# An expert's two weight matrices in one transfer of 1 MB per block, in place of two of 512 KB

**Profiler page.** One profiled execution on the slowest core, in us unless ns is written; L12 is line 12 of the kernel. 1 busy time (PEld: TensorE's weight loads), 2 busy tenths in 40 slices (PEclk: granted clock), 3 DMA queues, 4 the chain that ended last, 5 costly groups with the idle time before them and its releaser, 6 DMA issues.

```text
span 1053.7 us, 21889 instructions
## 1 busy us (share of the span) xinstructions
PE 931.2 (88%) x8413; PEld 640.1 (61%) x8413; DVE 685.7 (65%) x1564; ACT 207.4 (20%) x297; POOL 385.5 (37%) x438
## 2 busy tenths in 40 slices
PE   1266899999999999999996499979987999997998
PEld 1256556666666666666644377767765874445887
DVE  7878756677676766776533788868886654104654
ACT  4810001011010101010001532222362211002332
POOL 2377556667667666766300322212033200000000
PEclk9977989999999999999997599989997999998999
DMA  8699988888888989888602899989832201003311
GB/s 223 237 323 357 418 299 295 268 304 296 294 285 294 311 260 303 299 289 273 212 21 89 258 316 322 316 333 301 281 128 82 79 33 47 1 0 121 117 60 40
DMA packets 62196, 231.43 MB, mean 220 GB/s; under 512 B 11013, under 2 KB 11553, under 8 KB 60813
## 3 DMA queue, kind: packets, MB, share of 16 engines
q0 software_dynamic: 30496, 142.35, 39.9%
q1 hardware_dynamic: 28589, 82.54, 23.1%
q10 hardware_dynamic: 3008, 5.13, 1.3%
HBM read 209.14 MB, written 20.84 MB: 218 GB/s over the span
## 4 chain that ended last, share of the span: by engine, by line
PE 77%; DMA 10%; DVE 6%; ACT 3%; issue 2%; POOL 1%; DVEq 0%; SPq 0%; POOLq 0%
PE ps L819 27%; PE ps L799 10%; PE ps L1059 8%; DMA mid<-in_f_w 6%; PE ps L959 5%; PE ps L1083 4%; PE ps L1098 4%; PE ps L970 4%; PE ps L802 3%; PE ps L1027 3%; DMA mid<-xs_d,src_i 3%; PE ps L1035 3%; PE ps L801 3%; PE ps L928 1%; ACT big L659 1%
## 5 line engine op out<-in xcount | busy, mean ns | idle before, releaser
L819 PE MATMUL ps<-big 128*128 128x512 f32 (+1 forms) x640 | 296.8, 608 | 1.8 <-DVE big L1293 1.7
L477 POOL DMA_INDIRECT mid<-xs_d,src_i x216 | 210.4, 974 | 144.4 <-PE ps L802 58.9
L1291 DVE TENSOR_TENSOR big<-ps,big 128x192 f32 x324 | 115.7, 357 | 133.9 <-PE ps L802 104.6
L819 PEld LDWEIGHTS ps<-big 128*128 128x128 f32 (+1 forms) x640 | 115.4, 190 | 123.6 <-issue 120.9
L799 PE MATMUL ps<-cb,mid 128*128 128x96 bf16 x1728 | 133.0, 208 | 22.6 <-DMA mid<-xs_d,src_i 13.6
L799 PEld LDWEIGHTS ps<-cb,mid 128*128 128x128 bf16 x1728 | 110.3, 97 | 48.3 <-issue 26.8
L801 PE MATMUL ps<-cb,mid 128*128 128x48 bf16 x864 | 127.0, 188 | 0.0
L477 POOL DMA_INDIRECT big<-xs_d,src_i x108 | 104.8, 971 | 56.8 <-PE ps L802 28.9
L802 PE MATMUL ps<-cb,mid 128*128 128x48 bf16 x864 | 125.4, 185 | 0.0
L1293 DVE TENSOR_TENSOR big<-ps,big 128x192 f32 x324 | 116.0, 358 | 11.2
L519 POOL DMA_INDIRECT big<-xn_d,tok_i x35 | 39.3, 1122 | 176.5 <-PE ps L947 107.0
(11 more groups left out here) (268 smaller groups left out, 1368.7 us busy)
## 6 DMA issues: line engine op xcount, KB each, us to landing
mid<-in_f_w SPq DMA_DIRECT2D x86, 512.0 KB, 5.2
ye_d<-mid SPq DMA_DIRECT2D x35, 256.0 KB, 5.5
big<-in_bases SPq DMA_DIRECT2D x8, 1024.0 KB, 9.2
mid<-xs_d,src_i POOLq DMA_INDIRECT x216, 4.8
big<-et_d SPq DMA_DIRECT2D x12, 216.0 KB, 6.1
mid<-in_x SPq DMA_DIRECT2D x3, 768.0 KB, 9.6
big<-in_x SPq DMA_DIRECT2D x9, 256.0 KB, 6.8
x_d<-big ACTq DMA_DIRECT2D x9, 256.0 KB, 4.8
```

The costliest lines, as they stand in the source:

```text
L477: pool.indirect_dma_start(edge_rows(c).rearrange("p s f -> p (s f)"), None, xs_d, bass.IndirectOffsetOnAxis(src_i[:, c:c + 1], 0)).then_in ...
L819: ins = MM(bank[0:rows(t), :], slot3(t)[:, k * NBASE + base, 0:rows(t)], bases_s[base][:, k, :], start=base + k == 0, stop=base == NBASE - ...
L1291: V.tensor_tensor(a, both[:, 0], a, ALU.add).then_inc(S["half_done"], 1)
```

**Timings so far.**

| | us |
|---|---|
| median of 3 runs | 1052.17 (1050.98 to 1053.3) |
| the profiled execution, its own time | 1055.2 |
| its span in the profile | 1053.7 |
| TensorE matmul busy | 931.2 (88%) |
| VectorE busy | 685.7 (65%) |
| ScalarE busy | 207.4 (20%) |
| GpSimd busy | 385.5 (37%) |
| DMA moved | 231.43 MB, mean 220 GB/s |
| stage of the 35 blocks, first up to last down | 597.4 to about 776 |

**Task.**

```python
def _L0_ffn_ref(x, w_gating, w1, w2):        # w1 (16, 512, 256), w2 (16, 256, 512)
    dispatch, combine, loss = top2_gating(x, w_gating)
    expert_inputs = jnp.einsum('bnd,bnec->ebcd', x, dispatch)
    hidden = jax.nn.relu(jnp.einsum('ebcd,edh->ebch', expert_inputs, w1))
    expert_outputs = jnp.einsum('ebch,ehd->ebcd', hidden, w2)
    return jnp.einsum('ebcd,bnec->bnd', expert_outputs, combine)

x = x + _L0_gnn_ref(_layernorm(x), bases, w_comp, h_bias, edge_weight1, src, dst, edge_type_32)
x = x + _L0_ffn_ref(_layernorm(x)[None], L0_ffn_w_gating, L0_ffn_w1, L0_ffn_w2)[0]
x = x + _L1_gnn_ref(_layernorm(x), wc, wn, bias, edge_index)
x = x + _L1_ffn_ref(_layernorm(x)[None], expert_weights, expert_indices, w1, w2)[0]
```

**Modification.** The host lays the two matrices of an expert side by side in each partition (8 KB per partition in DRAM, where there were 4 KB in each of two arrays). A block's two matrices get one buffer of 2048 elements per partition, three such buffers in the same memory, and one transfer of 1 MB loads it. That transfer waits for `down` of the block that used the buffer before; the earlier issue of the first matrix after `up` is gone. The semaphore counts are adapted.

```diff
 def matrices(name):
-    return 32 * ((NBLK + 2 - BLOCK_IN.index(name)) // 3) if name in BLOCK_IN else 0
+    return 16 * ((NBLK + 2 - BLOCK_IN.index(name)) // 3) if name in BLOCK_IN else 0
...
-        w1r = [m(at, 1024).rearrange("p (k h) -> p k h", k=NF) for at in (0, 1024, 6400)]
-        w2r = [m(at, 1024).rearrange("p (k f) -> p k f", k=2) for at in (2048, 3072, 7424)]
+        w12r = [m(at, 2048) for at in (0, 2048, 6400)]
+        w1r = [w[:, 0:1024].rearrange("p (k h) -> p k h", k=NF) for w in w12r]
+        w2r = [w[:, 1024:2048].rearrange("p (k f) -> p k f", k=2) for w in w12r]
...
-            def first_matrix(b):
+            def block_matrices(b):
 
                 experts[b] = block_expert(b)
-                sp.dma_start(w1r[b % 3], f0_w1[ds(experts[b], 1)].rearrange("o p (k h) -> p (o k) h", k=NF)).then_inc(S[BLOCK_IN[b % 3]], 16)
-
-            def second_matrix(b):
-
-                sp.dma_start(w2r[b % 3], f0_w2[ds(experts[b], 1)].rearrange("o p (k f) -> p (o k) f", k=2)).then_inc(S[BLOCK_IN[b % 3]], 16)
+                sp.dma_start(w12r[b % 3], f0_w12[ds(experts[b], 1)].rearrange("o p w -> p (o w)")).then_inc(S[BLOCK_IN[b % 3]], 16)
 
             for b in range(3):
-                first_matrix(b)
-                second_matrix(b)
-            sp.wait_ge(S["up"], 1)
-            first_matrix(3)
+                block_matrices(b)
             for b in range(NBLK):
-                if b + 4 < NBLK:
-                    sp.wait_ge(S["up"], b + 2)
-                    first_matrix(b + 4)
                 if b + 3 < NBLK:
                     sp.wait_ge(S["down"], b + 1)
-                    second_matrix(b + 3)
+                    block_matrices(b + 3)
                 sp.wait_ge(S["y_out"], b + 1)
                 sp.dma_start(ye_d[b * P:(b + 1) * P, :], ysb[:, b % 2]).then_inc(S[f"y_st{b % 2}"], 16)
...
             def up(b):
 
-                pe.wait_ge(S[BLOCK_IN[b % 3]], 32 * (b // 3 + 1))
+                pe.wait_ge(S[BLOCK_IN[b % 3]], 16 * (b // 3 + 1))
...
-        "w_gating": a["L0_ffn_w_gating"], "f0_w1": by_partition(a["L0_ffn_w1"]), "f0_w2": by_partition(a["L0_ffn_w2"]),
+        "w_gating": a["L0_ffn_w_gating"], "f0_w12": np.concatenate([by_partition(a["L0_ffn_w1"]), by_partition(a["L0_ffn_w2"])], axis=-1),
```

More of the change, by code:

```diff
@@ L119, in cols, with build @@
     return min(P, W - t * P)
-def build(nc, x, src_cols, dst_cols, wgt_cols, etype, dst_rows, bases, w_comp, h_bias, w_gating, f0_w1, f0_w2,
+def build(nc, x, src_cols, dst_cols, wgt_cols, etype, dst_rows, bases, w_comp, h_bias, w_gating, f0_w12,
           wc, wn, g1_bias, x_weights, x_indices, f1_w1, f1_w2, out):
```

**Estimate beforehand.** TensorE and the transfers were taken to bound each other in the expert stage: 6.3 + 4.3 = 10.6 us per two blocks, 0.35 us more per block, 11 us over 32 reloaded blocks, giving 1062 us, 8 in 10 between 1050 and 1079.

**Outcome.** New time over old: 1.027, so slower.

The changed kernel takes 1081.8 us (median of 10 runs, 1076.08 to 1085.41) against 1052.08 us for the kernel before in the same runs: 29.7 us longer, ratio 1.027, 95% interval 1.0246 to 1.0293. The forecast was 1062 us, with 8 chances in 10 for 1050 to 1079.

The account below looks back on a forecast made before the run.

Parts of the forecast that it names:

- The direction: Whole kernel: slower at 0.73, the same at 0.12, faster at 0.15; predicted 1062 us.
- a loop over two blocks: Expert stage: down product frees a buffer, load lands, up product starts; two blocks take the landing time plus 4.3 us.
- what follows the stage moves along: After the expert stage: a serial chain on TensorE follows, so the end moves by the same amount, 11 us.
- the landing time of the 1 MB: Expert stage, load issued behind the down product: 6.3 us as an estimate, between 5.5 and about 6.7 us at most.
- the landing of a 512 KB half: Expert stage before the change: 5.46 us, standing behind another 512 KB asked for earlier.
- 1.24 us, from one pair: SyncE's queue before: first matrix of block b+4 asked for this much ahead of the second of b+3.
- The other side: Expert-stage loads: no unneeded half ahead and longer rows, landing about 5.2 us, chain waits gone, 1046 us; faster had 0.15.

**Why the prediction was right in its direction and wrong in its size.**

The main cause: with three buffers, a load that goes out only when the down product frees its buffer is on the chain of waits with its whole 1 MB. Before, the expert's first matrix was asked for a block earlier, and only 512 KB of the block were left to ask for behind the down product. TensorE's waits for the experts' matrices rose from 9.2 to 34.8 us. With the kernel before changed only so that the first matrix too is asked for behind the down product, still as two transfers of 512 KB, it took 1075.8 us, 23.8 of the 29.7 us that the change cost. In the changed layout, giving the first half its early issue back took 1055.9 us in place of 1081.8. One 1 MB transfer per block, but with a fourth buffer, took 1043.2 us.

**The direction and the mechanism held.** The prediction said that TensorE and the transfers bind each other in a loop over two blocks, that two blocks take the landing time plus 4.3 us, and that the change lengthens the landing on that loop. The trace after shows the loop: 7.36 us of landing, then 4.26 us from the up product's start to the end of the next down product. It holds for six of the twelve turns; the other six run over a third block before TensorE waits on the chain again, and before the change only four of nine turns were over two blocks. It also said that what follows the stage moves along: the stage grew from 180.05 to 213.64 us in the profiles, and what follows it took 276.25 us both times.

**The step that failed: the landing time of the 1 MB was mis-sized.** The prediction took 6.3 us for it, 6.7 us at most, and reckoned 0.35 us more per block, 11 us in all. (Its own two times per block, 5.3 and 5.0 us, differ by 0.3.) On the chain it took 7.69 us in the mean of 13. The error lies in the reading of the trace before, in two parts. It took the landing of a 512 KB half as 5.46 us, the row it quoted; over the ten waits on that chain the mean is 6.29 us (5.61, 5.57, 5.46, 5.66, 5.97, 6.53, 9.32, 6.66, 6.68, 5.44). And it took 1.24 us, from one pair, as the time by which the other half in the queue, the first one of the next block, was asked for ahead, and then counted only part of it, on the thought that this start might be lost in the queue anyway. Over the same ten pairs it is 1.55 us in the mean (1.18 to 1.74). So before, 1 MB in two halves (of two blocks) was in 6.29 + 1.55 = 7.84 us after the first of them was asked for; after, 1 MB of one block was in 7.69 us after its issue. The sum of landing and head start, which the prediction took as the upper bound (6.7 us), was the likely case, and with the means of the trace before it would have come out near what was measured.

**A term was missing.** The expert's number is read into a SyncE register before a block's first transfer. Before, that stood ahead of the first half, off the chain; after, it stands between the down product and the issue, 0.44 us per turn of the loop. With the read put ahead of the wait the kernel took 1077.2 us, 4.6 us less, a difference that lies within the spread of the two measurements. The kernel with two late halves had the read on the chain as well.

**The sum with the measured terms.** Two blocks: 0.44 + 7.69 + 4.26 = 12.4 us, 6.2 each; measured from the first reload to the last, 6.25 us. Before: 0.02 + 6.29 + 4.26 = 10.6 us, 5.3 each; measured 5.18, since not every block of before waited. That 6.2 comes so near is in part luck, as half of the turns take three blocks: the two kinds took 6.0 and 6.5 us per block. The measured difference, 1.07 us a block over 31 intervals, is 33 us, as the stage of the profiles grew by 33.6; the medians of the kernels differ by 29.7.

**A part that was not thought of: TensorE's own work got 7.9 us longer.** It did the same 1162 matmuls of the stage in 178.40 us busy, against 170.48. Where it waits longest, the granted clock falls afterwards; in the kernel after:

```profile
715.00:726.00 11.00, 5.58 (x41) 4.07 (x39) 6.47 (x10) 2.53 (x5) 2.40 (x2) 0.97 1.01 394
726.00:733.00 7.00, 6.85 (x26) 5.36 (x27) 2.58 (x4) 0.38 (x1) 0.00 (x0) 0.57 0.54 221
733.00:740.00 7.00, 6.70 (x54) 5.41 (x53) 5.74 (x10) 2.63 (x5) 2.20 (x2) 1.00 0.74 232
```

TensorE was busy for 5.58 of 11 us, and in the next 7 us the granted clock was 0.57 of full, mostly the level of 1.2 GHz; it worked through 26 matmuls there and through 54 in the 7 us behind. The kernel before has this once, at the loads of the graph layer's weights (granted 0.64 from 705 to 713 us); the kernel after also shows 0.93 in 620 to 640 and 0.91 in 760 to 780 us, where the kernel before was at 1.00 in both. In all, TensorE was busy at the lower level for 16.1 us of this stage after (in 619.4 to 622.8, 704.8 to 708.2, 725.3 to 732.1 and 776.5 to 779.9 us) and for 5.1 us before (703.9 to 710.8). At half speed that costs (16.1 - 5.1) / 2 = 5.5 us more, an estimate from these rows. The rest, 2.4 us, is near what the up products show: in the chain the sixteen matmuls of one take 2.05 us after a wait and 1.79 us without one, and there are 12 waits more (22 against 10), 3.1 us by the same kind of estimate. That the waits bring the clock down is read from the order of events. The other kernels point the same way: with the first half's early issue back in the new layout, TensorE waited 10.9 us for the matrices and was busy for 171.6 us in the stage; with two late halves, 28.6 and 179.0 us. No run separated the clock from the waits.

**The other side did not happen.** The prediction's strongest way to a gain was that the queue would no longer put a half that nobody needs yet ahead of the one waited for, and that longer rows move faster. The landing of the second half, 6.29 us with the first of the next block ahead of it, did not fall but rose to 7.69 for the whole. Rows of 8 KB in place of 4 KB brought no gain that the runs show. In 600 to 770 us SyncE's queue took 77.0% of the engines' time for 43.78 MB before and 65.0% for 36.29 MB after, 2% more per byte; with four buffers and the same long rows it took 74.9% for 44.31 MB, 4% less. The Trainium skill, "DMA: Bandwidth & Descriptors", section "Rules for kernel authors", asks for at least 1 MiB per transfer for bandwidth, and in its line on overlap to issue early and wait late. The runs here agree with the second, 38.6 us between three and four buffers, and show no gain for the first in the step from 512 KB to 1 MB.

**What to carry to other kernels.**

Before two transfers into a ring of buffers are merged, look when each half's buffer comes free: the merged one starts at the later of the two and lands with all its bytes, so the head start of the earlier half is lost if the load is on the chain (here a half asked for 6.1 us ahead; landing on the chain 6.29 before, 7.69 us after). Size such a loop from the mean of all its turns in the chain of waits, not from the one that is quoted, and look what else on the issuing queue, such as a register load, gets between the release and the issue. If one large transfer is wanted, give it another buffer; its landing may then be longer (8.4 us here) without a wait on the chain.

**What the runs showed of the hardware that was not expected.**

- Two 512 KB transfers from one queue, the second issued 1.55 us behind the first, were in 7.84 us after the first issue (means on the chain); one of 1 MB beside the same stores and gathers was in 7.69 us; two of 512 KB issued 0.43 us apart, in the kernel with both halves late, were in 7.0 us. Single loads of 1 MB spread from 5.1 to 10.5 us, so whether one transfer or two is quicker for the same bytes is not shown.
- Between an issue and its first data lay about 1 us: the first 8 KB packets of the load issued at 684.42 us began at about 685.4 us, while the last packets of the store ahead of it in the queue were moving. The fastest landing of 512 KB was 3.1 us (before), that of 1 MB 5.1 us (after), so twice the size was not twice the time. The Trainium skill, "DMA: Bandwidth & Descriptors", section "Anatomy of one DMA", says of a DMA that GpSimd issues that it has a fixed cost beside one that grows with its size; these two minima, of loads that SyncE issued, agree with that form, and with 3.1 + 3.1 - 5.1 = 1.1 us for the fixed part by an estimate from them alone.
- Loading one register from memory on SyncE takes 0.27 us; ahead of an issue it took 0.3 us more than no load (0.44 against 0.14 us from the end of the down product to the issue).
